# Attention stage of a one-core transformer block: biases folded into the projection weights, normed residual rows made by ScalarE, feature map without a ReLU pass

## The diff under test

- The four projection biases and `norm1` go into the weights once, ahead of the loop: VectorE scales `qkvg` by `norm1`, TensorE makes (bias minus column sum) in a PSUM bank with two matmuls, VectorE adds a 128th of it to every row. `r1_t` is copied out as r1 transposed plus 1; since a layer-normed row sums to 0, the product then carries the bias. The four bias matmuls a step are gone.
- ScalarE makes `ln`, the layer-normed rows in full, from the second root and its own offset: 4 more activations a step, at the end of `i`'s queue, behind the copy of `r2_t` and ahead of the next `values_gates`. `r1` has 2 buffers, `ln` 5. `residual_scale` is gone; the residual addition is one `tensor_tensor` over all four tiles.
- The two rotary additions become `scalar_tensor_tensor` with +1 inside; exp gets a bias of -1; `phi = max(min(exp, 1), turned_qk)`. The ReLU is gone, and `rotary` of the next step waits for `phi`, which now reads `turned_qk`.
- GpSimd's offset has 8 columns in place of 4, and its root waits for `ln` in place of `r1`.

```diff
-                        pool.wait_ge(sig["r1_ready"], j - 1)
+                        pool.wait_ge(sig["ln_ready"], j - 1)
...
-                    pool.tensor_tensor(offset[j % 2][:], neg_mean[:], root_pair[j % 2][:, 0, :], ALU.mult).then_inc(sig["rms1_ready"], 1)
+                    pool.tensor_tensor(offset_pair[j % 2][:], spread(neg_mean[:], 2, inner=False), root_pair[j % 2][:], ALU.mult).then_inc(sig["rms1_ready"], 1)
...
-                    nc.scalar.activation(exp_qk[:], turned_qk[:], ACT.Exp)
-                    nc.scalar.activation(relu_qk[:], turned_qk[:], ACT.Relu).then_inc(sig["act_done"], 1)
+                    nc.scalar.activation(exp_qk[:], turned_qk[:], ACT.Exp, bias=minus_one[:, 0:1]).then_inc(sig["act_done"], 1)
...
-                    copy_out(r1_t[(i + 2) % 2][:], "r1_t", i + 2, core.norm1[:])
+                    ring.await_filled(act, "r1_t", i + 2)
+                    ins = nc.scalar.activation(r1_t[(i + 2) % 2][:], ring.bank("r1_t", i + 2)[:], ACT.Identity, bias=core.c("ones")[:, 0:1], scale=1.0)
+                    ring.empty(ins, "r1_t", i + 2)
...
+                j = i + 2
+                if within(j):
+                    if j >= 5:
+                        ring.await_emptied(act, "wo", j - 5)
+                    for b in range(BATCH):
+                        last = nc.scalar.activation(ln[j % 5][:, b, :], core.x[:, b, j, :], ACT.Identity,
+                                                    bias=offset_pair[j % 2][:, 1, b:b + 1], scale=root_pair[j % 2][:, 1, b:b + 1])
+                    last.then_inc(sig["ln_ready"], 1)
...
+            nc.vector.tensor_scalar(qkvg, qkvg, core.norm1[:], None, ALU.mult).then_inc(sig["scaled"], 1)
+            vec.wait_ge(sig["summed"], 1)
+            nc.vector.scalar_tensor_tensor(qkvg, num_ps[:, 0, :], 1.0 / D, qkvg, ALU.mult, ALU.add).then_inc(sig["folded"], 1)
...
                 if i >= 1 and q == 0:
                     vec.wait_ge(sig["act_done"], i)
+                    vec.wait_ge(sig["phi_ready"], i)
...
-            def residual_scale(j):
...
-                    nc.vector.tensor_tensor(split(turned_qk)[:, :, 0, :], split(turned_qk)[:, :, 0, :], split(sin_part)[:, :, 1, :], ALU.add)
+                    nc.vector.scalar_tensor_tensor(split(turned_qk)[:, :, 0, :], split(turned_qk)[:, :, 0, :], 1.0, split(sin_part)[:, :, 1, :],
+                                                   ALU.add, ALU.add)
...
-                    for b in range(BATCH):
-                        ins = nc.vector.scalar_tensor_tensor(core.a1[:, b, j, :], r1[j % 5][:, b, :], unscale[j % 4][:, b:b + 1],
-                                                             ring.bank("wo", j)[:, b * D:(b + 1) * D], ALU.mult, ALU.add)
+                    vec.wait_ge(sig["ln_ready"], j + 1)
+                    ins = nc.vector.tensor_tensor(core.a1[:, :, j, :], ln[j % 5][:], ring.bank("wo", j)[:].rearrange("p (b d) -> p b d", b=BATCH),
+                                                  ALU.add)
...
-                    nc.vector.scalar_tensor_tensor(phi[i % 2][:], exp_qk[:], 1.0, relu_qk[:], ALU.min, ALU.add
+                    nc.vector.scalar_tensor_tensor(phi[i % 2][:], exp_qk[:], 1.0, turned_qk[:], ALU.min, ALU.max
                                                    ).then_inc(sig["phi_ready"], 1)
...
-                bias(bank[:].rearrange("p (t n) -> p t n", t=2), at, 2 * D, 2)
...
-                                            start=False, stop=(t == 1), skip_group_check=True)
+                                            start=True, stop=True)
...
+            nc.tensor.matmul(num_ps[:, 0, :], minus_one[:], qkvg, start=True, stop=False, skip_group_check=True)
+            nc.tensor.matmul(num_ps[:, 0, :], ones3, core.bias3[:, 0:4 * D], start=False, stop=True, skip_group_check=True
+                             ).then_inc(sig["summed"], 1)
```

More of the change, by code:

```diff
@@ L944, in attention @@
         mean_var = s.sb("mean_var", [P, BATCH, 2])
-        neg_mean, sd = (s.sb(n, [P, BATCH]) for n in ("neg_mean", "sd"))
+        neg_mean = s.sb("neg_mean", [P, BATCH])
         var_pair = [s.sb(f"var_pair{k}", [P, 2, BATCH]) for k in range(2)]
         root_pair = [s.sb(f"root_pair{k}", [P, 2, BATCH]) for k in range(2)]
-        unscale = [s.sb(f"unscale{k}", [P, BATCH]) for k in range(4)]
-        offset = [s.sb(f"offset{k}", [P, BATCH]) for k in range(2)]
+        offset_pair = [s.sb(f"offset_pair{k}", [P, 2, BATCH]) for k in range(2)]
         rms2 = s.sb("rms2", [P, BATCH])
         sum_sq = s.sb("sum_sq", [P, BATCH])
-        r1 = [s.sb(f"r1_{k}", [P, BATCH, D]) for k in range(5)]
+        r1 = [s.sb(f"r1_{k}", [P, BATCH, D]) for k in range(2)]
+        ln = [s.sb(f"ln{k}", [P, BATCH, D]) for k in range(5)]
         r1_t = [s.sb(f"r1_t{k}", [P, BATCH * P]) for k in range(2)]
@@ L1089, in _ @@
                     act.wait_ge(sig["rms1_ready"], j + 1)
-                    if j >= 5:
-                        ring.await_emptied(act, "wo", j - 5)
                     for b in range(BATCH):
-                        last = nc.scalar.activation(r1[j % 5][:, b, :], core.x[:, b, j, :], ACT.Identity,
-                                                    bias=offset[j % 2][:, b:b + 1], scale=root_pair[j % 2][:, 0, b:b + 1])
+                        last = nc.scalar.activation(r1[j % 2][:, b, :], core.x[:, b, j, :], ACT.Identity,
+                                                    bias=offset_pair[j % 2][:, 0, b:b + 1], scale=root_pair[j % 2][:, 0, b:b + 1])
                     last.then_inc(sig["r1_ready"], 1)
@@ L1217, in _ @@
                     split = lambda x: x[:].rearrange("p t (h s d) -> p (t h) s d", s=2, d=DK // 2)
-                    nc.vector.tensor_tensor(split(turned_qk)[:, :, 0, :], split(turned_qk)[:, :, 0, :], split(sin_part)[:, :, 1, :], ALU.add)
-                    nc.vector.tensor_tensor(split(turned_qk)[:, :, 1, :], split(turned_qk)[:, :, 1, :], split(sin_part)[:, :, 0, :], ALU.add
-                                            ).then_inc(sig["rope_ready"], 1)
+                    nc.vector.scalar_tensor_tensor(split(turned_qk)[:, :, 0, :], split(turned_qk)[:, :, 0, :], 1.0, split(sin_part)[:, :, 1, :],
+                                                   ALU.add, ALU.add)
+                    nc.vector.scalar_tensor_tensor(split(turned_qk)[:, :, 1, :], split(turned_qk)[:, :, 1, :], 1.0, split(sin_part)[:, :, 0, :],
+                                                   ALU.add, ALU.add).then_inc(sig["rope_ready"], 1)
                 if within(i - 1):
@@ L1278, in _ @@
                     measure(i + 3)
-                if within(i + 2):
-                    residual_scale(i + 2)
         @block.tensor
@@ L1353, in _ @@
                     pe.wait_ge(sig["r1_ready"], i + 2)
-                    turn("r1_t", i + 1, lambda b: r1[(i + 1) % 5][:, b, :])
+                    turn("r1_t", i + 1, lambda b: r1[(i + 1) % 2][:, b, :])
                 if within(i - 3):
```

11 lines of the change are left out of this document (6 added, 5 removed).

## The program it belongs to

```python
def rmsnorm(x, scale): return x / jnp.sqrt(jnp.mean(x*x, -1, keepdims=True)) * scale
def phi(x): return jax.nn.elu(x) + 1.0
def attention(x, Wq, bq, Wk, bk, Wv, bv, Wg, bg, Wo, bo):
    q = phi(apply_rope(heads(x @ Wq + bq)))
    k = phi(apply_rope(heads(x @ Wk + bk)))
    v = heads(x @ Wv + bv)
    g = heads(jax.nn.sigmoid(x @ Wg + bg))
    # chunks of 64 tokens: S += k^T v; Z += sum k; out = g * (q S) / (q Z + 1e-6)
    return out @ Wo + bo
a = ln(x)                                   # layer norm, no scale
a = a + attention(rmsnorm(a, norm1_scale), ...)
a = a + moe(rmsnorm(a, norm2_scale), ...)   # 8 experts, top 2
x = x + a
```

## Baseline

| | us |
|---|---|
| median of 3 runs | 792.88 (788.38 to 796.80) |
| the profiled execution's own time | 786.03 |
| its span in the profile | 784.2 |
| attention stage in it, first gather to last gate | 193.9 to 373.6 |

### Profiler output for the unedited kernel

One profiled execution on the slowest core, in us unless ns is written; L12 is line 12 of the kernel. 1 busy time (PEld: TensorE's weight loads), 2 busy tenths in 40 slices (PEclk: granted clock), 3 DMA queues, 4 the chain that ended last, 5 costly groups with the idle time before them and its releaser, 6 DMA issues. The chain is left out here.

```text
span 784.2 us, 10211 instructions
## 1 busy us (share of the span) xinstructions
PE 545.8 (70%) x2934; PEld 409.9 (52%) x2934; DVE 369.0 (47%) x1046; ACT 267.9 (34%) x665; POOL 415.7 (53%) x461
## 2 busy tenths in 40 slices
PE   4984989975059999984169999343227888778660
PEld 4732778854025677763147777243225666645340
DVE  5575344421146999756712212195662333225442
ACT  5652344432123557643024324053104444321100
POOL 5114777750778684101077776252127777537775
PEclk9997899997555999995569989755558999998885
DMA  7160355572111120134011222361003343622222
GB/s 214 55 178 19 107 147 147 151 125 60 42 45 45 28 68 28 34 115 134 0 51 48 51 55 47 96 189 44 14 10 81 104 107 104 84 62 81 81 79 65
DMA packets 81488, 62.64 MB, mean 80 GB/s; under 512 B 9270, under 2 KB 73915, under 8 KB 81436
## 3 DMA queue, kind: packets, MB, share of 16 engines
q1 hardware_dynamic: 69724, 37.98, 16.6%
q0 software_dynamic: 11712, 24.01, 14.2%
HBM read 36.39 MB, written 25.56 MB: 79 GB/s over the span
## 5 line engine op out<-in xcount | busy, mean ns | idle before, releaser
L754 POOL DMA_INDIRECT ffn_rows<-norm_rows,core_gather_id x158 | 154.4, 977 | 81.4 <-issue 39.6
L781 PE MATMUL ffn_gu_ps<-core_gate_up,ffn_rows_t 128*128 x316 | 92.6, 417 | 28.7 <-ACT ffn_rows_t L817 16.3
L852 DVE TENSOR_TENSOR ffn_hid<-ffn_gate,ffn_gu_ps 128x256 f32<-128x256 f32 x80 | 33.4, 418 | 150.0 <-ACT ffn_gate L824 149.8
L286 POOL DMA_INDIRECT attn_back<-ffn_out_rows,core_back_slot x64 | 64.1, 1002 | 40.3 <-POOLq L165 22.0
L781 PEld LDWEIGHTS ffn_gu_ps<-core_gate_up,ffn_rows_t 128*128 128x128 f32 x316 | 56.1, 198 | 50.2 <-issue 45.3
L286 POOL DMA_INDIRECT last_back<-ffn_out_rows,core_back_slot x64 | 60.4, 944 | 35.4 <-issue 19.2
L824 ACT ACTIVATE ffn_gate<-ffn_gu_ps 128x256 f32<-128x256 f32 x80 | 30.5, 381 | 83.8 <-PE ffn_gu_ps L781 83.7
L1494 ACT ACTIVATE moe_hid<-moe_hid_ps,core_b 128x320 f32<-128x320 f32 x64 | 33.4, 527 | 53.8 <-PE moe_hid_ps L1467 53.3
L1423 POOL DMA_INDIRECT moe_rows<-moe_rows,core_gather_id x40 | 38.4, 959 | 24.8 <-SPq L1400 12.9
L1433 POOL DMA_INDIRECT moe_pairs<-moe_out,core_scatter_id x40 | 39.0, 975 | 20.2 <-issue 11.3
L512 PE MATMUL front_t<-core_const,front_norm 128*128 128x128 f32 x64 | 17.7, 432 | 45.8 <-ACT front_norm L447 45.8
(11 more groups left out here) (196 smaller groups left out, 1146.3 us busy)
## 6 DMA issues: line engine op xcount, KB each, us to landing
ffn_out_rows<-ffn_out SPq DMA_DIRECT2D x78, 128.0 KB
norm_rows<-front_norm SPq DMA_DIRECT2D x16, 256.0 KB, 2.3
core_moe_w<-in_w SPq DMA_DIRECT2D x8, 512.0 KB
moe_pairs<-core_zero SPq DMA_DIRECT2D x4, 1024.0 KB
front_pair<-moe_pairs SPq DMA_DIRECT2D x8, 512.0 KB, 4.5
ffn_rows<-norm_rows,core_gather_id POOLq DMA_INDIRECT x158, 3.0
core_x<-in_x SPq DMA_DIRECT2D x8, 256.0 KB, 4.9
core_gate_up<-in_gate_up SPq DMA_DIRECT2D x1, 2048.0 KB, 8.3
```

The costliest lines, as they stand in the source:

```text
L286: pool.indirect_dma_start(out=self.got[j % self.depth][:, k, b, :], out_offset=None, in_=self.rows, in_offset=bass.IndirectOffsetOnAxis(ap ...
L754: pool.indirect_dma_start(out=rows[i % ring][:, h, :], out_offset=None, in_=core.norm_rows, in_offset=bass.IndirectOffsetOnAxis(ap=core.ga ...
L781: last = nc.tensor.matmul(gu_ps[q % 2][:, h, :], rows_t[q % 2][:, h * P:(h + 1) * P], core.gate_up[:, expert[2 * q + h], :], start=True, s ...
L852: nc.vector.tensor_tensor(hid[q % 2][:, 0:width(q), :], gate[q % 2][:, 0:width(q), :], gu_ps[q % 2][:, 0:width(q), FFN_HID:], ALU.mult).th ...
```

## Timing with the edit

The edit saved 0.67% of the run time.

The kernel changed: 788.75 us median of 20 runs (784.23 to 793.92); before, 793.75 us in 20 runs beside it (788.38 to 804.66). Ratio 0.9933, 95% interval 0.9912 to 0.9954, so 5 us or 0.7% less. A second measurement of the same changed kernel gave 0.9976 (0.9947 to 1.0004). Both agree with 0.5% less; neither is over 1%. The ratios leave out runs more than 1.5% above the fastest of their kernel, such as the one of 804.66 us.

A forecast was written before the change was run, and what follows sets the result against it. TensorE was taken to bound the stage's middle, VectorE half a microsecond behind, gathers its beginning. Terms 1.7 + 1.0 + 2.3 + 1.1 + 0.95 + 0.4 = 7.5 us off 792.9 gave 785.4 us; own range 783 to 788, overall 779 to 792.

The forecast's parts named there:

- rival B: ScalarE and GpSimd hold the steps: `ln` ahead of `values_gates` and GpSimd's chain bite fully; 789.1 us, chance 0.2.
- rival A: VectorE's strided rotary additions stream at half rate, 1.07 us more a step; 789.7 us, chance 0.09.
- Rival C: All savings arrive, with no charge for GpSimd or ScalarE and phi's wait free; 783.4 us, chance 0.17.
- E: Empty gain: stores or gathers alone set the end of the stage; 792.9 us, chance 0.02.
- Bias matmuls, 0.32 us each: TensorE at full clock: four bias matmuls a step removed, 1.28 us, so its step goes from 14.18 to 12.9 us.
- Folding the weights, nothing: Beginning of the stage: two VectorE operations and two matmuls lie in VectorE's idle 11.74 us and cost nothing.
- VectorE, 13.04 us a step: VectorE's step: 14.17 less 0.26 wait, 0.42 `residual_scale` and 0.5 addition, plus 0.05 for phi's wait.
- ScalarE, 0.1 us a step: Steps with `ln`: ScalarE's later queue delays `values_gates`, for which TensorE waits; 0.1 us, bounds 0 and 0.6.
- GpSimd, 0.7 us: Steps 272 to 314 us: GpSimd's chain makes its offset late in shorter steps; charge 0.7 us, bounds 0 and 1.4.
- The first part, 1.7 us: Stage before 258 us: gathers set the time until 244.56, then 1.7 us is saved; bounds 0.5 and 2.4.
- The last residual addition, 0.4 us: VectorE's addition at 359.54 us, with everything behind it waiting: 1.12 to 0.69, saving 0.4 us.
- Rival D, the clock: TensorE's granted clock rises later; a rise two steps late costs 13 us and gives 798.4 us; chance 0.1.

The follow-up runs named there:

- the fold alone: Kernel before with only the biases folded into the weights: ratio 0.9956 (0.9927 to 0.9985).
- ln alone: Kernel before with only ScalarE's layer-normed rows and the one wide residual addition: ratio 0.9963 (0.9927 to 0.9999).
- four additions: Changed kernel with the wide residual addition split again into four of 128 columns: ratio 0.9945 (0.9914 to 0.9976).
- moving `ln` away: Changed kernel with ScalarE's four `ln` activations moved ahead of the copies of `r1_t` and `r2_t`: ratio 0.9930 (0.9894 to 0.9967).
- both states were early: Changed kernel, VectorE's first state moved ahead of the gathered rows' additions, its second ahead of the rotary additions: ratio 0.9890 (0.9841 to 0.9940).
- both states and `ln` moved: Changed kernel with both VectorE states earlier in its queue and ScalarE's `ln` activations ahead of the `r1_t` copy: ratio 0.9898 (0.9859 to 0.9937).

## Looking back

### Why the prediction was right or wrong

The forecast was 7.5 us less (785.4 us); measured 5.0 by the medians and 5.3 by the ratio. It lay within the range and, as said, under 1%. It was right for mixed reasons, and in part by luck: the steps that TensorE bounds gave 1.1 us more than said, and the VectorE steps 2.1 us less. The prediction named windows of 13.0 to 13.3 us as the sign of being right; they were 13.8, and then 12.6 and 12.2. Its other sign, a stage shorter by 5 to 10 us, holds for the two profiles (6.6 us), but the same changed kernel in its second profile had a stage of 179.9 us, as long as before (179.7), mostly for the clock of its last step. The measured 788.75 us also lies beyond the 783 to 788 that the forecast had for itself; it stands beside the 789.1 of rival B and the 789.7 of rival A, whose mechanisms the runs don't show. Rival C (all of it arrives, 783.4) is out, and so is E: the fold alone has a ratio below 1 over its whole interval (0.9927 to 0.9985). By its steps:

- *Bias matmuls, 0.32 us each.* Too small. The step that TensorE bounds fell from 14.18 to 12.62 us, 0.39 us for each of four, although TensorE now also waits 0.16 us for phi in it (busy 12.46 us). The 0.32 was the bias's start to its products' start; the products behind f32 work also start closer together than behind the bf16 matmul (0.87 us against 1.06), which the row of one bias did not show. The two later steps gave 1.56 + 1.56 = 3.1 us where I had 1.1 + 0.95. For the second I had counted three bias matmuls; but heads follow the second numerators, 2.68 us after their start in both kernels, and between those of the kernel before, 325.96 and 339.70, there are four (327.08, 329.25, 332.74, 334.12).
- *Folding the weights, nothing.* As said. VectorE is done with it at 198.95 us and waits for the first gathered rows until 206.78:

```profile
195.01 0.49 DVE L1149 TENSOR_SCALAR core_qkvg<-core_qkvg,core_norm 128x512 f32<-128x512 f32 x1
198.26 0.69 DVE L1151 SCALAR_TENSOR_TENSOR core_qkvg<-attn_num_ps,core_qkvg 128x512 f32<-128x512 f32 x1 [2.76 <-PE attn_num_ps L1350]
...
206.78 2.31 DVE L298 SCALAR_TENSOR_TENSOR core_x<-attn_back,core_gates,core_x 128x128 f32<-128x128 f32 x8 [7.77 <-DMA attn_back<-ffn_out_rows,core_back_slot]
```

- *VectorE, 13.04 us a step.* The step that failed. Its busy sum was right (12.9), and that it would bound was not. I took off the wait of 0.26 us and 0.5 us for the addition, from 311.89 to 313.01, and did not ask whether den could start before 313.01. It could not: the numerators ended at 312.97, 1.3 us after the second state, and the wait and the additions together filled that time. The runs with ln alone (a wait of 0.69 us appears) and with four additions (no step changes) show it. From start to start of the operations the step lost 0.42 us of `residual_scale` and 0.10 us between the second state and den, in place of the 0.26 + 0.5, and gained 0.11 us where `rotary` now waits for phi (logits to the cosine product 0.21 us, before 0.10; I had 0.05) and 0.04 elsewhere: 14.17 - 13.80 = 0.37. The four steps gave 0.2 + 0.2 + 0.4 + 0.4 = 1.2 us where I had 1.0 + 2.3.
- *ScalarE, 0.1 us a step.* Not shown as a cost: moving `ln` away changed nothing in the changed kernel.
- *GpSimd, 0.7 us.* The sign that I named, ScalarE's `r1` waiting about 1 us for the offset, did not come: no wait is shown. But nothing was to spare either. The offsets ended at 286.25 and 300.04 us, one round of 13.8 us apart, and `r1` started 0.04 us after each. That the round did not set the steps is seen in the one from 300.05 to 313.85: no gathers are issued in it, GpSimd idles 6.3 and 4.1 us, and it takes the same 13.80. The mechanism showed itself when both states were early.
- *Rotary additions.* Unchanged at 692 ns, as forecast; rival A is out.
- *The first part, 1.7 us.* 64.23 to 63.37 = 0.9 us in the two profiles, but over all fourteen it lies between 59.4 and 64.4, and the changed kernel alone had 63.4 and 64.4. No size can be given.
- *The last residual addition, 0.4 us.* Row of after, the last addition on VectorE (before):

```profile
354.83 0.69 DVE L1237 TENSOR_TENSOR core_a<-attn_ln,attn_ring 128x512 f32<-128x512 f32 x1 [3.32 <-PE attn_ring L1378]
```

0.69 us for 1.12, as said.

- *Rival D, the clock.* I had read the clock of before as 0.50 up to 253 us; it had already been 1.00 once, from about 219.6 to 223.0. In the changed kernel it was 1.00 from 246.9 to 250.3, then 0.50 again, and 1.00 from 260.5 us on (before, from 253.8), so the sign that I had named, 0.50 beyond 256 us, did come; counted from the first gather the last rise was 5 us later than before, not the 15 that would have decided. In nine of the ten profiles of kernels with the fold the clock fell like this once more just after it had risen (to 0.50 for 3 to 14 us, beginning 53 to 59 us into the stage), and in none of the four without. That was not tested by itself; it may have cost some part of the first term.

Sum of the terms as they came, in the two profiles: 0.9 + 1.2 + 3.1 for the steps and beginning, and 1.4 at the end = 6.6 us. Of the 1.4, 0.4 is the last addition and 0.4 the one before it, which I had left out: ScalarE's squares now start 0.40 us ahead of den (348.09 and 348.49), where before they started with it (352.25 and 352.22), so TensorE's wait for `r2` falls from 0.90 to 0.47 us. The other 0.5 is the clock, which fell a little later in that execution.

### What to carry to other kernels

Before a saving is taken off a queue, look at what starts right behind it: if that operation starts just when another engine's result arrives, the work ahead of it is filling a wait. Shortening that work gains nothing, and the engine's idle time reads 0 all the same. Relieving the engine that bounds by 1.56 us a step gave 1.56 only where the next engine had time to spare; where it was half a microsecond behind, a loop over both left 0.1 us of it (fold only: 14.17 to 14.08), and 0.4 with the rest of the change. And when one execution's clock moves 6 us, compare windows of equal clock, not spans.

### What was not expected of the hardware

- A bf16 matmul with 3 rows and 512 columns ahead of f32 products cost a step that TensorE bounds 0.39 us at 2.4 GHz (1.56 us for four), more than its own 0.32 us from start to start.
- `scalar_tensor_tensor` with two f32 operands in SBUF, in groups of four columns, took 692 ns for 512 columns, the same as `tensor_tensor`.
- Four `tensor_tensor` of 128 columns with one operand in PSUM took 0.88 us, four `scalar_tensor_tensor` with a scalar from SBUF 1.12 us, one `tensor_tensor` of 512 columns 0.69 us.
- GpSimd's round of eight gathers and its roots took 13.8 us in the changed kernel and 14.26 us with both states and `ln` moved, with the same operations in it: single ones, such as the offset at 0.20 and 1.25 us, took longer there.
- The same kernel had the granted clock at 1.00 in one execution and 0.50 in another over its last step (11.29 and 17.13 us).
